# Attention of two batches moved ahead of the expert tiles, in one transformer layer with routed experts on one core

## Chip, cores and metric

One Trainium2 chip, one core of it. The metric is the device time of one execution in microseconds (us), measured for the whole program.

## The reference

Four batches of 1024 tokens with 128 features. `LN` is a layer norm without weights. The layer is attention plus a routed feed-forward layer, both on the normed rows, added to the input.

```
xn = LN(x)
out = x + attention(xn) + ffn(xn)
attention: Q,K,V = xn@wq+bq, xn@wk+bk, xn@wv+bv
           scores = Q K^T / sqrt(128), MASKED where col <= row + 1   (a row sees only later columns)
           softmax(scores) @ V @ wo + bo
ffn(x):    t = rmsnorm(x) * norm_scale ;  g = t @ gate_w.T + gate_b      (32 experts)
           top 4 of g per token, softmax of the 4 -> combine
           h = swiglu(t @ w1[e] + b1[e]) ;  y = h @ w2[e] + b2[e]
           x + sum over the 4 experts of combine * y
```

## The kernel before, in words

All data are fp32. `P` is 128, `BT` is 8 row tiles of 128 tokens per batch, `TILES` is 32. The semaphores are placed by hand and each engine's program is one fixed list, so the order of the calls in each engine's function is the order of the work. The work has three stages.

**Stage 1, routing.** The rows are normed and transposed, the gate logits are made, the top four experts of each token are marked in `member`, and TensorE counts and ranks the members (`count`, `ranks`). VectorE makes a plan of 160 expert tiles of 128 rows from the counts (`make_plan`), TensorE turns it into one row (`plan_to_row`), and `plan_in_row` copies that row to where the engines load registers from it. `addresses(r)` works out where the rows of batch `r` go, and GpSimd scatters the rows of `tt` to `slots` in HBM with 128 indirect DMAs (L443), in eight half batches. `pad_rows_behind` writes a block of zero rows behind each expert, half of it issued by SyncE and half by ScalarE. ScalarE also makes `tt` (`rms_rows`), the base of the result in `xs` (`start_output`), and keeps the ranks (`keep_ranks`).

**Stage 2, the tiles.** 80 pairs of tiles run in one software pipeline: SyncE loads rows to `xg` when GpSimd has dispatched the level that the pair needs, TensorE transposes (L708), multiplies by `w1` (L718) and by `w2` (L727), ScalarE copies `w1` of the expert aside, does the Silu and evicts (the eviction to `ye`, L923, is the last step of a pair), VectorE adds biases and multiplies. SyncE stores `ye` to `ys` in HBM. VectorE also has an `aside(n)` after each pair `n`: `place` (where each token's four rows of `ys` will lie), the token weights, `last_rows` at n = 40, `last_tiles` at n = 46 and `pick_weights` from n = 50. `last_tiles` tells GpSimd which tile each gather must wait for, and GpSimd waits for it before its first gather.

**Stage 3, attention.** `attend(c, r)` handles batch `c` on three engines and starts the projections and the first scores of the next batch `r`. For row tile `i` of eight: scores, row maximum, exponential, transpose, copy, then `values(c, i)`, whose sums lie in one PSUM bank (`o_ps_t`), and `add_attention`, which scales them into `xs`. `comb_T` and `expert_bias` add the `b2` rows, `add_bias` takes them to `xs`. Beside it GpSimd gathers the rows of `ys` with 128 indirect DMAs (L462, 32 groups of four) to a ring of 64 rows (`fetched_row`: `tt` and `fetched_s`), and `sums` (L1292) adds one group at a time to `xs`: group `8c + m` at place `m` of `attend(c)`. A group goes into the ring when the one 16 groups before it has been summed.

The wait ahead of the gathers and the gate of each group:

```python
            pool.wait_ge(last_known, 5)
            for i, (k, h) in enumerate(FETCHES):
...
                pool.wait_ge(tiles_done, tiles_reg)
                if 4 * i >= RING:
                    pool.wait_ge(summed, 4 * i + 4 - RING)
```

Of the kernel before, what the change touches and what calls it, by code (L numbers as in the profile page):

```python
# [13 lines left out]
P = 128  # L14
D = 128
# [28 lines left out]
LEAD = 3  # L44

# [29 lines left out]
def layer(nc, x, wqkv, bq, bk, bv, wo, bo, norm_scale, gate_wT, gate_b, w1, w2, b1, b2, out):  # L75
# [4 lines left out]
    with ctx:  # L80
# [109 lines left out]
        ye = sb("ye", [P, U, D])  # L190

        rank_e = qT[:].rearrange("p (j e) -> p j e", e=E)
        one_row, row_step = kT[:, 0:BLOCKS], kT[:, BLOCKS:2 * BLOCKS]
        start_row = kT[:, 2 * BLOCKS:3 * BLOCKS + 1]
        v_flat = v[:].rearrange("p j d -> p (j d)")
        through = v_flat[:, 0:BLOCKS].rearrange("p (h e) -> p h e", e=E)
        fresh = v_flat[:, BLOCKS:2 * BLOCKS].rearrange("p (h e) -> p h e", e=E)
        hollow = v_flat[:, 2 * BLOCKS:3 * BLOCKS].rearrange("p (h e) -> p h e", e=E).bitcast(I32)
        hit = probT[:, 1, 0:BT * E].rearrange("p (j e) -> p j e", e=E)
        slot = probT[:, 1, BT * E:2 * BT * E].rearrange("p (j e) -> p j e", e=E)  # L200
        full = probT[:, 1, 2 * BT * E:2 * BT * E + BLOCKS + E].rearrange("p (h e) -> p h e", e=E)
# [6 lines left out]
        fetched_s = sb("fetched_s", [P, RING // 2, D])  # L208
# [24 lines left out]
        def rank_ps_of(r):  # L233
            return (rt_ps_t, o_ps_t)[r % 2][:, 0:BT * E].rearrange("p (j e) -> p j e", e=E)

# [61 lines left out]
        def _(sp):  # L297
# [26 lines left out]
            pad_rows_behind(sp, 0, E // 2)  # L324
# [142 lines left out]
        def _(pe):  # L467
# [61 lines left out]
            def comb_T(c):  # L529
                for g in range(2):  # L530
                    upto(pe, p_done, BT * c + 3 + g)
                    for j in range(4):
                        last = pe.transpose(big[0:E + 1, g, 512 + P * j:512 + P * j + P], comb[:, BT * c + 4 * g + j, :],  # L533
                                            ident[:])
                    last.then_inc(ct_ps, 1)

            def expert_bias(c):
                for g in range(2):
                    upto(pe, ct_done, 2 * c + g + 1)
                    for j in range(4):  # L540
                        last = pe.matmul(big[:, g, 512 + P * j:512 + P * j + P],  # L541
                                         combT[:, P * (4 * g + j):P * (4 * g + j + 1)], b2_s[:], start=True, stop=True)
                    last.then_inc(b2_ps, 1)

            def project_qk(r, g):
                for w in range(2):
                    if g == 0:
                        upto(pe, b2_added, 2 * r - 1 + w if r else 0)
                    else:
                        upto(pe, qk_done, 4 * r + 1 + w)  # L550
                    pe.matmul(big[:, w, 512:1024], wqkv_s[:, w, :], xnT[:, r, 512 * g:512 * g + 512],  # L551
                              start=True, stop=True).then_inc(qk_ps, 1)

            def first_qk(g, w):

                if g == 0 and w == 0:
                    pe.wait_ge(ranks_kept, BATCHES)
                    pe.wait_ge(last_known, 2)
                else:
                    upto(pe, qk_done, 2 * g + w - 1)  # L560
                pe.matmul((o_ps_t, rt_ps_t)[w][:], wqkv_s[:, w, :], xnT[:, 0, 512 * g:512 * g + 512],
                          start=True, stop=True).then_inc(qk_ps, 1)

            def first_v(g):
                pe.wait_ge(qk_done, 3 + g)
                for j in range(4):
                    last = pe.matmul((o_ps_t, rt_ps_t)[g][:, P * j:P * j + P],
                                     xnT[:, 0, P * (4 * g + j):P * (4 * g + j + 1)], wvo_s[:], start=True, stop=True)
                last.then_inc(v_ps, 1)

            def project_v(r):
                for g in range(2):
                    upto(pe, pt_done, 12 * r - 12 + (PT_AT[4], 12)[g] if r else 0)
# [21 lines left out]
            def transpose_probs(c, i):  # L595
                upto(pe, p_done, BT * c + i + 1)
                if i == 0:
                    upto(pe, v_done, 2 * c + 2)

                    pe.wait_ge(y_done, PAIRS)  # L600
# [9 lines left out]
            def sum_values(c):  # L610
                upto(pe, acc_done, BT * c)
                for j in range(BT - 1):
                    last = pe.matmul(o_ps_t[:, 0:2], v[:, j, :], ones2[:], start=(j == 0), stop=(j == BT - 2))  # L613
                last.then_inc(vs_ps, 1)

            def values(c, i):
# [3 lines left out]
                else:  # L620
                    upto(pe, acc_done, BT * c + i)
                nb = BT - i
                for j in range(nb):
                    last = pe.matmul(o_ps_t[:, 0:D], probT[:, i % 2, P * j:P * j + P], v[:, i + j, :],  # L624
                                     start=(j == 0), stop=(j == nb - 1 and i < BT - 1))
                if i == BT - 1:
                    last = pe.matmul(o_ps_t[:, 0:D], vs_pad[:], ident[:], start=False, stop=True)
                last.then_inc(o_ps, 1)

            def attend(c, r):  # L630
# [8 lines left out]
                comb_T(c)  # L639
# [6 lines left out]
                expert_bias(c)  # L646
# [90 lines left out]
            for n in range(-T_AHEAD, PAIRS):  # L737
# [4 lines left out]
                if n == PAIRS - 2:  # L742
                    pe.wait_ge(l_done, 2 * PAIRS - 2)
                    scores(0, 0)
                if n == PAIRS - 1:
                    pe.wait_ge(l_done, 2 * PAIRS)
                    scores(0, 1)
# [8 lines left out]
                if 50 <= n < 54:  # L756
                    first_qk((n - 50) // 2, n % 2)
                if 54 <= n < 56:
                    first_v(n - 54)


            pe.wait_ge(weighed, 1)
            for c in range(BATCHES):
# [4 lines left out]
        def _(act):  # L768
# [37 lines left out]
            def qk(c, g, w):  # L806
                upto(act, qk_ps, 4 * c + 2 * g + w + 1)
                bank = (o_ps_t, rt_ps_t)[w][:] if c == 0 else big[:, w, 512:1024]
                act.activation((qT, kT)[w][:, 512 * g:512 * g + 512], bank, ACT.Identity,  # L809
                               bias=(bq_scaled[:, 0:1], bias_s[:, 1:2])[w], scale=(SCALE, 1.0)[w]).then_inc(qk_done, 1)  # L810

            def v_in(r, g):
                upto(act, v_ps, 2 * r + g + 1)
                bank = (o_ps_t, rt_ps_t)[g][:] if r == 0 else mid[:, 1 - g, :]
                act.copy(v[:, 4 * g:4 * g + 4, :], bank.rearrange("p (j d) -> p j d", d=D))\
                   .then_inc(v_done, 1)

            def v_sum(c):
                upto(act, vs_ps, c + 1)
                act.copy(vs_pad[:, P - 2:P], o_ps_t[:, 0:2]).then_inc(vs_done, 1)  # L820
# [16 lines left out]
            def comb_T(c):  # L837
                for g in range(2):
# [3 lines left out]
                    act.copy(combT[:, 512 * g:512 * g + 512], big[0:E + 1, g, 512:1024]).then_inc(ct_done, 1)  # L842

            def attend(c, r):
                probs_T(c, 0)
# [5 lines left out]
                probs_T(c, 2)  # L851
                exps(c, 4)
                probs_T(c, 3)
                comb_T(c)
# [4 lines left out]
                probs_T(c, 6)  # L859
                exps(c, 7)  # L860
# [4 lines left out]
                probs_T(c, 7)  # L865
                if r is not None:
# [17 lines left out]
            rms_rows(2)  # L884
            rms_rows(3)
            pad_rows_behind(act, E // 2, E)
            start_output(1)
            keep_ranks(1)
            start_output(2)
            keep_ranks(2)  # L890
            start_output(3)
            keep_ranks(3)
# [37 lines left out]
            for n in range(-T_AHEAD, PAIRS):  # L930
                if is_pair(n + HW_AHEAD):
                    tile_S(n + HW_AHEAD)
                if n == -W_AHEAD:

                    act.wait_ge(planned, PLAN)
                    act.wait_ge(addressed, addresses_made(BATCHES - 1, 1))
# [12 lines left out]
                if n == 50:  # L949

                    act.wait_ge(placed, BATCHES)
                if 50 <= n < 54:
                    qk(0, (n - 50) // 2, n % 2)
                if 54 <= n < 56:
                    v_in(0, n - 54)


            exps(0, 0)
            for c in range(BATCHES):
# [4 lines left out]
        def _(dve):  # L964
# [120 lines left out]
            def add_attention(c, k):  # L1085
# [4 lines left out]
                if k >= 4:  # L1090
# [7 lines left out]
                dve.scalar_tensor_tensor(xs[:, t, :], o_ps_t[:, 0:D], rden[:, k:k + 1], xs[:, t, :], ALU.mult, ALU.add)\  # L1098
# [3 lines left out]
            def add_bias(c, g):  # L1102
                dve.wait_ge(b2_ps, 2 * c + g + 1)
                if g == 0:
                    dve.wait_ge(acc_done, BT * c + 4)
                    upto(dve, summed, n_sum[0])
                rows = xs[:, BT * c + 4 * g:BT * c + 4 * g + 4, :]
                dve.tensor_tensor(rows, rows, big[:, g, 512:1024].rearrange("p (j d) -> p j d", d=D), ALU.add)\  # L1108
# [186 lines left out]


# [35 lines left out]
            plan_in_row()  # L1332
            addresses(2, 0, BT)
            make_tables()
            addresses(3, 0, BT)
# [32 lines left out]
            def aside(n):  # L1368
# [11 lines left out]
                elif 50 <= n < 50 + 4 * BATCHES:  # L1380
                    pick_weights((n - 50) // 4, (n - 50) % 4)
# [14 lines left out]
            def attend(c, r):  # L1396
                row_max(c, 2)
                sums(8 * c + 0, 8 * c + 0 + 1)
                row_max(c, 3)
                add_attention(c, 0)  # L1400
                sums(8 * c + 1, 8 * c + 1 + 1)
                row_max(c, 4)
                add_attention(c, 1)
                sums(8 * c + 2, 8 * c + 2 + 1)
                row_max(c, 5)
                add_attention(c, 2)
                sums(8 * c + 3, 8 * c + 3 + 1)
                row_max(c, 6)
                add_attention(c, 3)
                sums(8 * c + 4, 8 * c + 4 + 1)  # L1410
                row_max(c, 7)
                add_bias(c, 0)
                add_bias(c, 1)
                sums(8 * c + 5, 8 * c + 5 + 1)
                add_attention(c, 4)
                add_attention(c, 5)
                sums(8 * c + 6, 8 * c + 6 + 1)
                add_attention(c, 6)
                add_attention(c, 7)
                if r is not None:  # L1420
                    row_max(r, 0)
                    row_max(r, 1)
                sums(8 * c + 7, 8 * c + 7 + 1)

            row_max(0, 0)
            row_max(0, 1)
            for c in range(BATCHES):
                attend(c, c + 1 if c + 1 < BATCHES else None)


PAD_READY = 23
# [30 lines left out]
```

## Time and profile before

| | us |
|---|---|
| median of three runs | 413.76 |
| lowest and highest of them | 412.85, 420.57 |
| the profiled execution's own time | 413.79 |
| span of the profiled execution | 412.0 |
| TensorE busy | 323.5 |
| VectorE busy | 281.4 |
| GpSimd busy | 258.9 |
| ScalarE busy | 251.5 |

The span runs from the first to the last instruction; the time of the execution has 1.8 us around it. Starts and lengths in the rows are microseconds from the start of the span. PE is TensorE, DVE VectorE, ACT ScalarE, POOL GpSimd and SP SyncE. An execution is known to some 2%, so a change under that can't be told from none.

### The profile page before, as it was taken

What the parts mean: (1) busy time and instruction counts of PE and PEld (TensorE: products, weight loads), DVE (VectorE), ACT (ScalarE), POOL (GpSimd) and SP (SyncE); (2) the same over time, 40 slices, a digit from 0 to 9 for tenths busy, and PEclk for the clock granted to TensorE, in tenths of its full rate; (3) what the DMA queues carried; (4) which work ended last, traced back from release to release, by engine and by line L of the source; (5) the groups of instructions that cost most, each with busy time, mean ns of one, the idle gap of its engine ahead of it and who ended that gap; (6) DMA issues with size and microseconds to landing.
All of it is one profiled execution on the core that took longest, in us unless ns stands there. A gap on an engine that the chain in (4) does not pass through costs nothing. (4 is left out here: it accounts for less than half of the span.)

```text
span 412.0 us, 8991 instructions
## 1 busy us (share of the span) xinstructions
PE 323.5 (79%) x2181; PEld 270.9 (66%) x2181; DVE 281.4 (68%) x1064; ACT 251.5 (61%) x657; POOL 258.9 (63%) x283
## 2 busy tenths in 40 slices
PE   4674922797898777576889878979899989989963
PEld 2463811687887676566768768848758847856852
DVE  5987677257988785744988997835746556665563
ACT  1559704777888775668779778855445436544520
POOL 4037767777777777776077777777777777770000
PEclk9755685669999998988999999999999999999995
DMA  6999997335574646354455556631112111122110
GB/s 166 416 380 408 403 330 203 111 98 178 166 206 145 192 118 188 101 178 127 119 153 157 157 161 178 174 103 53 51 53 58 51 52 53 53 77 57 52 51 27
DMA packets 72356, 61.83 MB, mean 150 GB/s; under 512 B 9169, under 2 KB 62834, under 8 KB 72050
## 3 DMA queue, kind: packets, MB, share of 16 engines
q1 hardware_dynamic: 61810, 43.42, 33.3%
q0 software_dynamic: 8192, 16.79, 13.8%
q10 hardware_dynamic: 2304, 1.05, 0.9%
q8 instruction: 19, 0.31, 0.4%
q14 instruction: 31, 0.25, 0.2%
HBM read 27.61 MB, written 33.62 MB: 149 GB/s over the span
## 5 line engine op out<-in xcount | busy, mean ns | idle before, releaser
L443 POOL DMA_INDIRECT slots<-tt,pos x128 | 127.7, 998 | 60.3 <-issue 36.3
L718 PE MATMUL big<-prob,probT 128*128 128x128 f32 x640 | 92.3, 291 | 13.5 <-issue 4.3
L718 PEld LDWEIGHTS big<-prob,probT 128*128 128x128 f32 x640 | 84.1, 204 | 19.1 <-ACT prob L899 11.6
L1355 DVE TENSOR_SCALAR prob<-big,b_s 128x128 f32<-128x128 f32 x160 | 55.1, 344 | 43.1 <-PE big L718 36.9
L462 POOL DMA_INDIRECT tt<-ys,back x64 | 65.5, 1023 | 30.3 <-issue 30.0
L462 POOL DMA_INDIRECT fetched_s<-ys,back x64 | 61.4, 959 | 19.5 <-issue 18.9
L727 PE MATMUL mid<-w_s,probT 128*128 x320 | 54.6, 295 | 5.9 <-DVE probT L1365 5.3
L917 ACT COPY probT<-w_s 128x256 f32 x160 | 55.8, 397 | 0.0
L1357 DVE TENSOR_SCALAR prob<-big,b_s 128x128 f32<-128x128 f32 x160 | 54.6, 341 | 0.3
L899 ACT ACTIVATE prob<-big,bias_s 128x256 f32<-128x256 f32 x80 | 37.8, 472 | 25.4 <-PE big L708 24.1
L727 PEld LDWEIGHTS mid<-w_s,probT 128*128 128x128 f32 x320 | 43.7, 197 | 13.3 <-issue 12.5
L624 PE MATMUL o_ps_t<-v,probT 128*128 128x128 f32 x288 | 40.0, 286 | 6.4 <-DVE xs L1098 6.4
L624 PEld LDWEIGHTS o_ps_t<-v,probT 128*128 128x128 f32 x288 | 36.1, 197 | 13.2 <-issue 11.5
L708 PE MATMUL big<-ident,xg 128*128 128x128 f32 x160 | 32.9, 290 | 15.1 <-DMA xg<-slots 14.9
L835 ACT COPY probT<-mid 128x512 f32<-128x512 f32 (+3 forms) x48 | 21.4, 481 | 34.0 <-PE mid L606 29.7
L905 ACT ACTIVATE prob<-prob 128x256 f32<-128x256 f32 x80 | 33.4, 418 | 11.1 <-DVE prob L1355 10.3
L589 PE MATMUL big<-kT,qT 128*128 128x512 f32 (+3 forms) x96 | 36.6, 490 | 1.0 <-ACT kT L809 1.0
L1080 DVE TENSOR_REDUCE neg_m<-big 128x1 f32<-128x1024 f32 (+7 forms) x32 | 24.1, 754 | 18.1 <-PE big L592 18.0
L1365 DVE SCALAR_TENSOR_TENSOR probT<-prob 128x256 f32<-128x256 f32 x80 | 33.1, 414 | 2.4 <-issue 2.4
L923 ACT COPY ye<-mid 128x256 f32<-128x256 f32 x80 | 29.7, 371 | 7.5 <-PE mid L727 6.1
L708 PEld LDWEIGHTS big<-ident,xg 128*128 128x128 f32 x160 | 20.4, 149 | 18.0 <-DMA xg<-slots 17.9
L826 ACT ACTIVATE prob<-big,neg_m 128x1024 f32<-128x1024 f32 (+7 forms) x32 | 23.9, 746 | 8.4 <-DVE neg_m L1080 8.4
(210 smaller groups left out, 461.7 us busy)
## 6 DMA issues: line engine op xcount, KB each, us to landing
ys<-fetched_s SPq DMA_DIRECT2D x4, 2560.0 KB, 24.6
xg<-slots SPq DMA_DIRECT2D x160, 64.0 KB
ys<-ye SPq DMA_DIRECT2D x40, 256.0 KB, 2.3
w_s<-w SPq DMA_DIRECT2D x1, 4096.0 KB, 14.3
xs<-x SPq DMA_DIRECT2D x4, 512.0 KB, 5.1
w_s<-w SPq DMA_DIRECT2D x1, 2048.0 KB, 19.6
slots<-tt,pos POOLq DMA_INDIRECT x128, 4.8
out<-xs SPq DMA_DIRECT2D x8, 256.0 KB, 2.3
```

Source lines behind the costliest of these rows:

```text
L443: pool.indirect_dma_start(slots, bass.IndirectOffsetOnAxis(pos[:, n:n + 1], 0), tt[:, n // K, :], None).then_inc(scattered[h], 16)
L462: pool.indirect_dma_start(fetched_row(4 * i + j), None, ys, bass.IndirectOffsetOnAxis(back[:, n:n + 1], 0))\
L589: last = pe.matmul(big[:, i % 2, a:a + n], qT[:, P * i:P * i + P], kT[:, P * i + a:P * i + a + n], start=True, stop=(a > 0 or i == BT - 1))
L624: last = pe.matmul(o_ps_t[:, 0:D], probT[:, i % 2, P * j:P * j + P], v[:, i + j, :], start=(j == 0), stop=(j == nb - 1 and i < BT - 1))
L708: last = pe.transpose(big[:, n % 2, P * i:P * i + P], xg[:, 2 * pair + i, :], ident[:])
L718: last = pe.matmul(big[:, n % 2, at:at + P], wx[:, n % 2, i, P * w:P * w + P], xgT[:, n % 2, P * i:P * i + P], start=True, stop=True)
L727: last = pe.matmul(mid[:, n % 2, P * i:P * i + P], hw[:, n % 2, P * i:P * i + P], w2_s[:, bass.ds(e * D, D)], start=True, stop=True)
L899: act.activation(xgT[:, s, :], big[:, s, 0:256], ACT.Copy, scale=bias_s[:, 2:3]).then_inc(xg_done, 1)
L905: act.activation(sl[:, s, :], hg[:, s, :], ACT.Silu, scale=ALPHA).then_inc(sl_done, 1)
L917: act.copy(wx[:, n % 2, i, :], w1_s[:, bass.ds(e * (2 * D), 2 * D)]).then_inc(wx_done, 1)
L1355: dve.tensor_scalar(hg[:, s, P * i:P * i + P], big[:, s, at:at + P], b1_s[:, 0, bass.ds(e, 1)], LIMIT, ALU.add, ALU.min).then_inc(g_done, 1)
L1357: dve.tensor_scalar(hl[:, s, P * i:P * i + P], big[:, s, at + P:at + 2 * P], b1_s[:, 1, bass.ds(e, 1)], 1.0 + LIMIT, ALU.add, ALU.min).the ...
```

## The change

- `AHEAD = 2`: `attend(0)` and `attend(1)` run between the plan and the tiles. The projections of batch 0 go between `ranks(1)`, `count(3)` and `plan_to_row`; `scores(0, 0)` goes ahead of `ranks(3)`, `scores(0, 1)` behind it.
- In these two batches there is no `comb_T`, `expert_bias`, `add_bias` and no `sums`. Their biases are made at n = 58, 61, 66 and 69 of the tiles and added at n = 64, 65, 72 and 73. `pick_weights` starts at n = 48.
- In `attend(0)` ScalarE does what it did ahead of the tiles: `keep_ranks(2)`, `keep_ranks(3)`, `rms_rows(2)`, `rms_rows(3)` and `start_output(1)` to `(3)`; VectorE does `make_tables` and `addresses(3)` there.
- From batch 1 on `values` alternates between two PSUM banks.
- All 32 groups of `sums` run beside `attend(2)` and `attend(3)`: 16 in each.
- The plan's work memory moves from `qT`, `kT`, `v` and `probT` to `fetched_s`, and all padding is issued by SyncE.
- The projections of batch 2 take the place of those of batch 0 at n = 50 to 55 of the tiles.

The core of the diff:

```diff
+            project_qk(0, 0)
             count(2)
             ranks(2)
             count(3)
+            project_qk(0, 1)
+            project_v(0)
             plan_to_row()
+            scores(0, 0)
             ranks(3)
+
+            pe.wait_ge(plan_back, 2)
+            scores(0, 1)
+            for c in range(AHEAD):
+                attend(c, c + 1 if c + 1 < AHEAD else None)
...
             def sum_values(c):
-                upto(pe, acc_done, BT * c)
+                if c == 0:
+                    pe.wait_ge(ranks_kept, BATCHES - 1)
...
+            def value_bank(c, i):
+
+                return rt_ps_t if c == 0 else (o_ps_t, rt_ps_t)[i % 2]
...
-                    upto(pe, acc_done, BT * c + i)
+                    upto(pe, acc_done, BT * c + i - (1 if c else 0))
...
+                for c in range(AHEAD):
+                    if n == 58 + 8 * c:
+                        comb_T(c)
+                    if n == 61 + 8 * c:
+                        expert_bias(c)
...
-            for c in range(BATCHES):
+            for c in range(AHEAD, BATCHES):
                 attend(c, c + 1 if c + 1 < BATCHES else None)
```

ScalarE and VectorE, with the new functions:

```diff
+            def aside(m):
+
+                if m == 0:
+                    keep_ranks(2)
+                    rms_rows(2)
+                elif m == 1:
+                    rms_rows(3)
+                elif m == 2:
+                    start_output(1)
+                elif m == 3:
+                    keep_ranks(3)
+                    start_output(2)
+                else:
+                    start_output(3)
...
             def attend(c, r):
+                first = c == 0
+                if first:
+                    aside(0)
                 probs_T(c, 0)
...
+            def beside(c, m):
+
+                if c == 0:
+                    if m == 0:
+                        make_tables()
+                    elif m == 3:
+                        addresses(3, 0, BT)
+                elif c >= AHEAD:
+                    sums(SUMS[c - AHEAD][m], SUMS[c - AHEAD][m + 1])
...
-                elif 50 <= n < 50 + 4 * BATCHES:
-                    pick_weights((n - 50) // 4, (n - 50) % 4)
+                elif 48 <= n < 48 + 4 * BATCHES:
+                    pick_weights((n - 48) // 4, (n - 48) % 4)
+                elif n >= 64 and n % 8 in (0, 1) and (n - 64) // 8 < AHEAD:
+                    add_bias((n - 64) // 8, n % 8)
...
+SUMS = [(0, 1, 3, 5, 7, 9, 11, 13, 16), (16, 18, 20, 22, 25, 28, 32, 32, 32)]
```

## Rows read from the trace of the kernel before

**Rows 1.** Page, part 2: 40 slices of 10.3 us, busy tenths; PEclk granted clock.
```profile
POOL 4037767777777777776077777777777777770000
PEclk9755685669999998988999999999999999999995
```

**Rows 2.** Page, part 5: scatters, the gathers to `tt`, and the tile transposes.
```profile
L443 POOL DMA_INDIRECT slots<-tt,pos x128 | 127.7, 998 | 60.3 <-issue 36.3
...
L462 POOL DMA_INDIRECT tt<-ys,back x64 | 65.5, 1023 | 30.3 <-issue 30.0
...
L708 PE MATMUL big<-ident,xg 128*128 128x128 f32 x160 | 32.9, 290 | 15.1 <-DMA xg<-slots 14.9
```

**Rows 3.** Timeline of GpSimd: last scatter, first gather, last gather.
```profile
192.83 0.96 POOL L443 DMA_INDIRECT slots<-tt,pos  x1 [0.30 <-issue]
204.71 0.98 POOL L462 DMA_INDIRECT tt<-ys,back  x1 [10.92 <-issue]
...
369.49 0.94 POOL L462 DMA_INDIRECT fetched_s<-ys,back  x1 [0.30 <-issue]
```

**Rows 4.** Timeline of VectorE: the last step of `last_tiles`.
```profile
202.31 0.15 DVE L1232 TENSOR_SCALAR needed<-last_tile 1x4 int32<-1x4 int32 x1
```

**Rows 5.** Page, part 6: DMA issues, KB each, median us from issue to landing.
```profile
tt<-ys,back POOLq DMA_INDIRECT x64, 2.5
```

**Rows 6.** Timeline at the end: the seventh `values` of the last batch, last sums.
```profile
403.98 1.20 PE L624 MATMUL o_ps_t<-v,probT 128*128 128x128 f32 x4 [0.83 <-DVE xs L1098]
...
408.17 1.14 DVE L1292 SCALAR_TENSOR_TENSOR xs<-fetched_s,wk,xs 128x128 f32<-128x128 f32 x4
```

**Rows 7.** Evictions of pairs 0, 16, 39, 47 and 79 to `ye`, timeline of ScalarE.
```profile
88.88 0.37 ACT L923 COPY ye<-mid 128x256 f32<-128x256 f32 x1 [0.38 <-PE mid L727]
...
121.89 0.37 ACT L923 COPY ye<-mid 128x256 f32<-128x256 f32 x1
...
180.97 0.37 ACT L923 COPY ye<-mid 128x256 f32<-128x256 f32 x1 [0.38 <-PE mid L727]
...
202.68 0.37 ACT L923 COPY ye<-mid 128x256 f32<-128x256 f32 x1
...
272.62 0.37 ACT L923 COPY ye<-mid 128x256 f32<-128x256 f32 x1 [1.69 <-PE mid L727]
```

**Rows 8.** Timeline of stage 1: last count, the plan's row, start of the last ranks.
```profile
53.54 0.37 PE L508 MATMUL big<-member,ones_bf 128*128 128x64 bf16 x8
...
65.03 0.68 DVE L1160 CAST plan_row<-big 1x512 int32<-1x512 f32 x1 [0.30 <-PE big L482]
...
71.39 5.00 PE L519 MATMUL o_ps_t<-member,ones_bf 128*128 128x256 bf16 x24 [6.47 <-ACT qT L804]
```

**Rows 9.** One period of attention: windows; PE, PEld, DVE, ACT, POOL, clock, DMA.
```profile
343.26:377.18 33.92, 31.73 (x203) 24.28 (x204) 20.30 (x61) 16.25 (x37) 20.77 (x22) 1.00 0.22 61
```

**Rows 10.** The chain that ended last, inside that period: start, us, what.
```profile
352.64 0.87 PE big L533 x8
...
358.69 1.98 PE big L541 x16
...
362.73 1.14 DVE xs L1292 x4
...
364.32 1.29 DVE xs L1108 x2
...
367.67 0.91 PE o_ps_t L624 x6
368.57 0.88 PE big L551 x2
```

**Rows 11.** Timeline of ScalarE: one `rms_rows`, start, us from first start to last end.
```profile
30.62 3.17 ACT L790 ACTIVATE tt<-xs,rms_shift,rms_scale 128x128 f32<-128x128 f32 x8
```

**Rows 12.** Timeline: the slowest gather, and VectorE beside it.
```profile
232.60 2.20 POOL L462 DMA_INDIRECT tt<-ys,back  x1 [0.31 <-issue]
232.76 1.22 DVE L1268 TENSOR_TENSOR xn<-xn,comb 128x1024 f32<-128x1024 f32 x1
```

More of the change, by code:

```diff
@@ L44 @@
 LEAD = 3
+AHEAD = 2
 T_AHEAD, W_AHEAD, H_AHEAD, HW_AHEAD = 4, 3, 2, 1
@@ L190, in layer @@
         ye = sb("ye", [P, U, D])
[L192 to L201, printed above, removed]
+        fetched_s = sb("fetched_s", [P, RING // 2, D])
+        early = fetched_s[:].rearrange("p t d -> p (t d)")[:, 4 * D:]
+        rank_e = early[:, 0:TILES * E].rearrange("p (j e) -> p j e", e=E)
+        at = TILES * E
+        one_row, row_step = early[:, at:at + BLOCKS], early[:, at + BLOCKS:at + 2 * BLOCKS]
+        start_row = early[:, at + 2 * BLOCKS:at + 3 * BLOCKS + 1]
+        at += 3 * BLOCKS + 1
+        through = early[:, at:at + BLOCKS].rearrange("p (h e) -> p h e", e=E)
+        fresh = early[:, at + BLOCKS:at + 2 * BLOCKS].rearrange("p (h e) -> p h e", e=E)
+        hollow = early[:, at + 2 * BLOCKS:at + 3 * BLOCKS].rearrange("p (h e) -> p h e", e=E).bitcast(I32)
+        at += 3 * BLOCKS
+        hit = early[:, at:at + BT * E].rearrange("p (j e) -> p j e", e=E)
+        slot = early[:, at + BT * E:at + 2 * BT * E].rearrange("p (j e) -> p j e", e=E)
+        full = spare[:, 2 * BLOCKS:3 * BLOCKS + E].rearrange("p (h e) -> p h e", e=E)
         xgT = prob[:, 0, 0:512].rearrange("p (s n) -> p s n", s=2)
@@ L610, in sum_values @@
             def sum_values(c):
-                upto(pe, acc_done, BT * c)
+                if c == 0:
+                    pe.wait_ge(ranks_kept, BATCHES - 1)
+                else:
+                    pe.wait_ge(acc_done, BT * c)
+                if c == 1:
+                    pe.wait_ge(ranks_kept, BATCHES)
+                if c == AHEAD:
+                    pe.wait_ge(b2_added, 2 * AHEAD)
                 for j in range(BT - 1):
-                    last = pe.matmul(o_ps_t[:, 0:2], v[:, j, :], ones2[:], start=(j == 0), stop=(j == BT - 2))
+                    last = pe.matmul(value_bank(c, 0)[:, 0:2], v[:, j, :], ones2[:], start=(j == 0), stop=(j == BT - 2))
                 last.then_inc(vs_ps, 1)
@@ L638, in attend @@
                 scores(c, 4)
-                comb_T(c)
+                if c >= AHEAD:
+                    comb_T(c)
                 values(c, 1)
@@ L645, in attend @@
                 scores(c, 6)
-                expert_bias(c)
+                if c >= AHEAD:
+                    expert_bias(c)
                 values(c, 3)
@@ L756, in _ @@
                 if 50 <= n < 54:
-                    first_qk((n - 50) // 2, n % 2)
+                    next_qk((n - 50) // 2, n % 2)
                 if 54 <= n < 56:
-                    first_v(n - 54)
-            pe.wait_ge(weighed, 1)
-            for c in range(BATCHES):
+                    next_v(n - 54)
+                for c in range(AHEAD):
+                    if n == 58 + 8 * c:
+                        comb_T(c)
+                    if n == 61 + 8 * c:
+                        expert_bias(c)
+            for c in range(AHEAD, BATCHES):
                 attend(c, c + 1 if c + 1 < BATCHES else None)
@@ L851, in attend @@
                 probs_T(c, 2)
+                if first:
+                    aside(1)
                 exps(c, 4)
                 probs_T(c, 3)
-                comb_T(c)
+                if first:
+                    aside(2)
+                if c >= AHEAD:
+                    comb_T(c)
                 probs_T(c, 4)
@@ L859, in attend @@
                 probs_T(c, 6)
+                if first:
+                    aside(3)
                 exps(c, 7)
@@ L865, in attend @@
                 probs_T(c, 7)
+                if first:
+                    aside(4)
                 if r is not None:
@@ L883, in _ @@
             keep_ranks(0)
[L884 to L887, printed above, removed]
+            for g in range(2):
+                for w in range(2):
+                    qk(0, g, w)
+            v_in(0, 0)
+            v_in(0, 1)
             keep_ranks(1)
[L889 to L892, printed above, removed]
+            exps(0, 0)
+            for c in range(AHEAD):
+                attend(c, c + 1 if c + 1 < AHEAD else None)
+            act.wait_ge(o_ps, BT * AHEAD)
             def tile_X(n):
@@ L948, in _ @@
                     act.activation(lg[:], lg[:], ACT.Exp).then_inc(weighing, 1)
-                if n == 50:
-                    act.wait_ge(placed, BATCHES)
                 if 50 <= n < 54:
-                    qk(0, (n - 50) // 2, n % 2)
+                    qk(AHEAD, (n - 50) // 2, n % 2)
                 if 54 <= n < 56:
-                    v_in(0, n - 54)
-            exps(0, 0)
-            for c in range(BATCHES):
+                    v_in(AHEAD, n - 54)
+                for c in range(AHEAD):
+                    if n == 58 + 8 * c:
+                        comb_T(c)
+            exps(AHEAD, 0)
+            for c in range(AHEAD, BATCHES):
                 attend(c, c + 1 if c + 1 < BATCHES else None)
@@ L1089, in add_attention @@
                 upto(dve, summed, n_sum[0])
-                if k >= 4:
+                if k >= 4 and c >= AHEAD:
                     dve.wait_ge(b2_added, 2 * c + 2)
@@ L1294, in sums, with attend @@
                 n_sum[0] = 4 * i1
+            def beside(c, m):
+                if c == 0:
+                    if m == 0:
[4 more added lines that the diff above has]
+                    sums(SUMS[c - AHEAD][m], SUMS[c - AHEAD][m + 1])
+            def attend(c, r):
+                row_max(c, 2)
+                beside(c, 0)
+                row_max(c, 3)
+                add_attention(c, 0)
+                beside(c, 1)
+                row_max(c, 4)
+                add_attention(c, 1)
+                beside(c, 2)
+                row_max(c, 5)
+                add_attention(c, 2)
+                beside(c, 3)
+                row_max(c, 6)
+                add_attention(c, 3)
+                beside(c, 4)
+                row_max(c, 7)
+                if c >= AHEAD:
+                    add_bias(c, 0)
+                    add_bias(c, 1)
+                beside(c, 5)
+                add_attention(c, 4)
+                add_attention(c, 5)
+                beside(c, 6)
+                add_attention(c, 6)
+                add_attention(c, 7)
+                if r is not None:
+                    row_max(r, 0)
+                    row_max(r, 1)
+                beside(c, 7)
             moments(0, 1)
@@ L1332, in _ @@
             plan_in_row()
+            row_max(0, 0)
             addresses(2, 0, BT)
-            make_tables()
-            addresses(3, 0, BT)
+            row_max(0, 1)
+            for c in range(AHEAD):
+                attend(c, c + 1 if c + 1 < AHEAD else None)
             assert n_address[0] == addresses_made(BATCHES - 1, 1)
@@ L1393, in _ @@
                 aside(n)
[L1396 to L1427, printed above, removed]
+            row_max(AHEAD, 0)
+            row_max(AHEAD, 1)
+            for c in range(AHEAD, BATCHES):
                 attend(c, c + 1 if c + 1 < BATCHES else None)
+SUMS = [(0, 1, 3, 5, 7, 9, 11, 13, 16), (16, 18, 20, 22, 25, 28, 32, 32, 32)]
 PAD_READY = 23
```

76 lines of the change are left out of this document (44 added, 32 removed).

## The prediction

> **What bounds the kernel now.** I read the slices first, then GpSimd's groups and timeline, then the evictions of the pairs, then one period of attention and the chain. The slices show three stages: routing to about 77 us, tiles to 273 us, attention to 412 us. GpSimd is at work in nearly every slice but has four empty ones at the end [rows 1]. TensorE is the busiest engine, and in an attention period it works 31.7 of 33.9 us [rows 9]; the chain that ended last runs through attention, mostly on TensorE. That invites the thought that the kernel is a sum of TensorE work, and that attention fits into tile waits. The view that decides this change is another one: GpSimd's list. It makes 128 scatters, waits 10.9 us, and makes 128 gathers from 204.71 to 370.43 us [rows 2, 3]. The gathers are 165.7 us of work in one piece, 1.29 us each (0.95 busy and 0.30 of issue for most). Their start isn't set by GpSimd, but by `last_tiles`, the step behind pair 46 on VectorE: it ends at 202.46 and the first gather begins 2.25 later [rows 3, 4]. When the gathers end, 41.6 us of span are left. This distance is the slack of the gather chain. The question is whether the change keeps it.
>
> **What must follow the last gather.** In the new order VectorE's place 5 of `attend(3)` holds groups 28 to 31. Group 31 lands 2.5 us after its last gather [rows 5]; its four sums take 1.14 [rows 6] with 0.1 around them. Behind them stand `add_attention` 4 and 5 (0.6 each, from the 0.16 and 0.35 us instructions and their gaps), then 6 and 7. With two banks `values(6)` starts when 4 is added and `values(7)` when 5 is, but each takes 1.2 us on a clock that has fallen by then, as `values(6)` does now [rows 6]; so some 4.1 us from the sums to the last addition. The store and the end take 2.7 us: from 409.31, where the last sum ends now, to 412.0 [rows 6]. Together 2.5 + 1.2 + 4.1 + 2.7 = 10.5 us. So the gathers may move back by 41.6 - 10.5 = 31.1 us at no cost. Each us beyond that is a us of the result.
>
> **How far `last_tiles` moves back: stage 1.** `project_qk(0, 0)` is two matrix products of 0.88 us at the full clock [rows 10], put ahead of `count(2)`, where TensorE has no idle time and the clock is partly half: 1.8 to 3.5 us, and the plan waits for `count(3)`, which ends at 53.91 now [rows 8]. I take 2.5. `project_qk(0, 1)` and `project_v(0)` (1.8 + 1.8, double at the half clock) lie in the 8.7 us in which TensorE waits for the plan, so they cost nothing; if that cover were gone, up to 3 us. The plan's row begins at 65.03 [rows 8] and so at 67.5. `scores(0, 0)` (2.1 to 4.1), the last ranks (6 at the half clock, as now [rows 8], 3 at the full one) and `scores(0, 1)` (1.8 to 3.5) stand ahead of `attend(0)` on TensorE, which starts it at 77.5 (75 to 81). All 32 paddings on SyncE take some 22 us (16 of them take 11 on each of two engines now) and end near 81; `xg` isn't wanted before 135 and the padding not before the last dispatch, so nobody waits for that, and ScalarE is rid of its 16.
>
> **`attend(0)`.** A period is 33.9 us with the next batch's projections and scores [rows 9]. Out of it go `comb_T` (0.87), `expert_bias` (1.98) [rows 10] and the detour over VectorE between `values(4)` and `values(5)`: 1.14 of sums and 1.29 of biases [rows 10], which with the waits around them leave TensorE some 4 us less idle. That gives 27. ScalarE gets five runs of eight rows, `rms_rows(2)` and `(3)` and `start_output(1)` to `(3)`, of 3.2 us each [rows 11]: 16 us. It was busy 16.3 us of a period [rows 9], so it now has 32, in a list where it alternates with TensorE: `exps(4)`, `exps(7)` and `qk(1, 1, 1)` stand behind a run each. Following the list through with these lengths I find `exps(4)` at 90, `exps(7)` at 102, the first scores of batch 1 at 109 and its transposes at 115: 37.5 us (31 to 42). `make_tables` (3.2) and `addresses(3)` (2.1) on VectorE lie beside ScalarE's runs.
>
> **`attend(1)`** has nobody to prepare. The last batch now takes 30.0 us from its first transposes to its last values; less 2.9 of biases, 4.3 of the detour and 1.3 at the end for the second bank is 21.5 (20 to 24). It ends at 136.5.
>
> **The tiles up to pair 47.** From the first transposes to the first eviction it is 12.2 us now, 2.0 of them VectorE's and ScalarE's wait for the last addresses and part at the half clock [rows 1]; I take 10.5 (9 to 12), so pair 0 is out at 147, where it is out at 88.88 now [rows 7]: 58 later. Now the tiles wait for rows that GpSimd hasn't dispatched yet (TensorE 14.9 us over the tiles [rows 2], the longest from 157 to 199 us). GpSimd's scatters don't move, and end at 193.8 [rows 3], when pair 22 is out: a pair needs its level far later than it comes, so this wait goes. The first 16 pairs, hardly disturbed, take 33.0 us, 2.06 each; pairs 39 to 47 take 21.7 because of the two exponentials and their table loads [rows 7], 1 to 2 of it from the half clock. So pair 47 comes 39 x 2.06 + 20.6 = 101 us after pair 0 (97 to 106) instead of 113.8. This is what the early attention gives back before `last_tiles`: 12.8 us.
>
> **The sum.** `last_tiles` moves by 58.1 - 12.8 = 45.3, the gathers start at 250 and, at 165.7 us, end at 415.7. 415.7 + 10.5 gives a span of 426.2, and with the 1.8 us around it 428. TensorE's attention isn't late: pair 79 now comes 69.9 us after pair 47 [rows 7], with 5.7 of biases more at 324; `attend(2)` begins near 328 and has 18 us of sums instead of 9, 36 us; `attend(3)` reaches its place 5 near 390 and stands there until 418. The gathers' own gates: a group needs tiles as late behind `last_tiles` as now, but for those 6 us, and only the first waits now; group 16 needs the sums of group 0, which come at about 331, and GpSimd is there at 333. That is a close tie: if those sums come late, all the rest moves with them, up to 7 us.
>
> **A rule and a row.** The slowest gather, 2.20 us, lies beside a `TENSOR_TENSOR` with two inputs in SBUF [rows 12]; two others of 1.8 and 2.1 lie beside the same line. The Trainium skill (SBUF — State Buffer, "Who interferes with whom") says that such an instruction takes only the shared read interface, which it infers does no harm to the making of descriptors; 128 gathers at 1.25 us are 160, and the run would end at 422.5. The trace does not agree, and the picks still lie in the run, so I keep 165.7.
>
> **Rivals.** (1) **The gathers aren't the end.** If they kept ahead (a shift under 31 us, or groups that go faster), the end would be attention's: 328 + 36 + 34 + 4, less 3 for the banks, 2.7 and 1.8: 403, faster by 2.6%. For it speaks that the chain now is all TensorE; against it that `last_tiles` still stands behind pair 46 and that nothing shortens 128 gathers. It needs an early attention of 45 us, not 59. (2) **The shift is 35 to 39, not 45**: full clock from the start, `attend(0)` at 31 and the tiles at 97. Then 418 to 422, within 2%, no faster. (3) **The ring closes** at group 16, or the half clock, granted for most of 69 to 86 us now [rows 1], holds through much of `attend(0)`: 433 to 438. This slower case is my forecast's own mechanism with a second wait.
>
> **How the numbers follow.** 0.75 for the gathers ending so late that the result is over 422 (rival 3 has 0.15 of it), 0.17 for rival 2 and its like, 0.08 for rival 1. The forecast is 428. All bounds of the terms at once give 412 to 445; as they don't fall together, the range is 414 to 438. The profiled execution (413.79) stands at the median (413.76). 2% is about what a measurement of this kernel can tell.
>
> **What would show it.** GpSimd's first gather near 250 and its last near 415, with a gap of some 55 us behind the scatters; VectorE's waits in `attend(3)` ending with the landing of gathers; hardly any wait of the tile transposes for `xg`; pair 0 at 147. I am wrong if the gathers end over 20 us before the span does, or if `attend(1)` ends before 125 or after 145.

## The result: 3.95% slower, and the profile after

The changed kernel takes 428.94 us (median of 4 runs, 426.02 to 430.56), the kernel before 413.31 beside it: a ratio of 1.040 with a 95% interval of 1.032 to 1.047. The forecast was 428, in a range of 414 to 438. The profiled execution took 427.79 us with a span of 426.0.

The page of the changed kernel: parts 1 and 2, the groups that answer to [rows 2], and part 4.

```profile
PE 318.4 (75%) x2181; PEld 266.1 (62%) x2181; DVE 280.1 (66%) x1064; ACT 250.4 (59%) x656; POOL 259.6 (61%) x283
...
PE   4555949966996888988986989888997979950101
...
POOL 4047677777777777770000057877777777777770
PEclk9765898997998699999998899999998999995555
...
PE 15%; POOL 8%; issue 4%; DVE 2%; DMA 1%; ACT 1%; POOLq 0%; SPq 0%; DVEq 0%
...
L464 POOL DMA_INDIRECT slots<-tt,pos x128 | 125.6, 981 | 60.3 <-issue 36.6
L483 POOL DMA_INDIRECT tt<-ys,back x64 | 68.5, 1070 | 75.7 <-issue 74.2
...
L1369 DVE SCALAR_TENSOR_TENSOR xs<-fetched_s,wk,xs 128x128 f32<-128x128 f32 x64 | 17.8, 347 | 28.1 <-DMA fetched_s<-ys,back 27.8
L758 PE MATMUL big<-ident,xg 128*128 128x128 f32 x160 | 32.2, 285 | 5.2 <-DMA xg<-slots 3.9
```

Every engine has as much work as before, TensorE 5 us less. The row of TensorE now thins out in the last four slices (`0101`), while GpSimd's, which had four empty slices at its end [rows 1], is full to the last but one, with its empty slices in the middle. The chain that ended last has 8% of GpSimd, which had none. The tile transposes wait 3.9 us for `xg` instead of 14.9 [rows 2].

GpSimd's timeline of the changed kernel, which answers to [rows 3]: last scatter, first gather, last gather.

```profile
190.35 1.40 POOL L464 DMA_INDIRECT slots<-tt,pos  x1 [0.30 <-issue]
248.26 0.98 POOL L483 DMA_INDIRECT tt<-ys,back  x1 [56.51 <-issue]
...
415.64 0.95 POOL L483 DMA_INDIRECT fetched_s<-ys,back  x1 [0.30 <-issue]
```

VectorE's timeline of the changed kernel: the end of `last_tiles` (answers to [rows 4]), the last groups of sums and what follows them.

```profile
245.86 0.15 DVE L1309 TENSOR_SCALAR needed<-last_tile 1x4 int32<-1x4 int32 x1
...
408.14 1.14 DVE L1369 SCALAR_TENSOR_TENSOR xs<-fetched_s,wk,xs 128x128 f32<-128x128 f32 x4 [3.37 <-DMA fetched_s<-ys,back]
413.19 1.14 DVE L1369 SCALAR_TENSOR_TENSOR xs<-fetched_s,wk,xs 128x128 f32<-128x128 f32 x4 [3.92 <-DMA fetched_s<-ys,back]
418.16 1.14 DVE L1369 SCALAR_TENSOR_TENSOR xs<-fetched_s,wk,xs 128x128 f32<-128x128 f32 x4 [3.83 <-DMA fetched_s<-ys,back]
...
422.61 0.35 DVE L1175 SCALAR_TENSOR_TENSOR xs<-rt_ps_t,rden,xs 128x128 f32<-128x128 f32 x1
```

A group is summed as soon as it lands, then VectorE waits 3.9 us for the next: the pace of the last groups is GpSimd's, five us a group. The last sums end at 419.30, the last addition at 422.96, the span at 426.0.

ScalarE's timeline of the changed kernel: the eviction of pair 0 (answers to the first of [rows 7]).

```profile
144.47 0.37 ACT L1004 COPY ye<-mid 128x256 f32<-128x256 f32 x1 [0.38 <-PE mid L777]
```

Pair 0 is out 55.6 us later than before; pair 47 at 246.24, 43.6 later; pair 79 at 319.74, 47.1 later. The tiles gave back 12.0 us up to pair 47.

### The profile page after: what moved, and what is told of

Read it like the earlier page. It is cut to its first block and busy times, and to the rows that moved or that the text cites. A ratio compares the mean times of both kernels' runs of the same rounds, so it can differ in the third digit from the quotient of the medians.

```text
span 426.0 us, 8962 instructions
## 1 busy us (share of the span) xinstructions
PE 318.4 (75%) x2181; PEld 266.1 (62%) x2181; DVE 280.1 (66%) x1064; ACT 250.4 (59%) x656; POOL 259.6 (61%) x283
## 5 line engine op out<-in xcount | busy, mean ns | idle before, releaser
L464 POOL DMA_INDIRECT slots<-tt,pos x128 | 125.6, 981 | 60.3 <-issue 36.6
L483 POOL DMA_INDIRECT tt<-ys,back x64 | 68.5, 1070 | 75.7 <-issue 74.2
L768 PE MATMUL big<-prob,probT 128*128 128x128 f32 x640 | 91.0, 288 | 12.6 <-issue 4.5
L768 PEld LDWEIGHTS big<-prob,probT 128*128 128x128 f32 x640 | 82.7, 201 | 18.4 <-ACT prob L980 10.6
L637 PE MATMUL mid<-ident,prob 128*128 128x128 f32 x144 | 23.0, 289 | 29.5 <-ACT prob L878 29.5
L619 PE MATMUL big<-kT,qT 128*128 128x512 f32 (+3 forms) x96 | 39.6, 523 | 3.0 <-ACT kT L862 3.0
L637 PEld LDWEIGHTS mid<-ident,prob 128*128 128x128 f32 x144 | 17.3, 149 | 33.7 <-ACT prob L878 33.0
L1369 DVE SCALAR_TENSOR_TENSOR xs<-fetched_s,wk,xs 128x128 f32<-128x128 f32 x64 | 17.8, 347 | 28.1 <-DMA fetched_s<-ys,back 27.8
```

The lines of the kernel that those rows point to most:

```text
L464: pool.indirect_dma_start(slots, bass.IndirectOffsetOnAxis(pos[:, n:n + 1], 0), tt[:, n // K, :], None).then_inc(scattered[h], 16)
L483: pool.indirect_dma_start(fetched_row(4 * i + j), None, ys, bass.IndirectOffsetOnAxis(back[:, n:n + 1], 0))\
L619: last = pe.matmul(big[:, i % 2, a:a + n], qT[:, P * i:P * i + P], kT[:, P * i + a:P * i + a + n], start=True, stop=(a > 0 or i == BT - 1))
L637: last = pe.transpose(mid[:, m, P * (j % 4):P * (j % 4) + P], prob[:, i % 2, P * j:P * j + P], ident[:])
L768: last = pe.matmul(big[:, n % 2, at:at + P], wx[:, n % 2, i, P * w:P * w + P], xgT[:, n % 2, P * i:P * i + P], start=True, stop=True)
```

## The experiments

All ratios are to the kernel before, run beside each kernel on the same chip.

**Delay the gathers alone.** The kernel before with one wait more, until 60 pairs are out (b_hold60) or 66 (b_hold66, the same line with 66):

```diff
             pool.wait_ge(last_known, 5)
+            pool.wait_ge(y_done, 60)
```

> The kernel before, with the gathers held back until pair 59 is out (a wait on the count of evicted pairs ahead of the first gather); nothing else is changed. If the gather chain has 31 us of slack, as the prediction says: pair 59 is out at 231.9 in the trace of before, the first gather starts near 232.5 instead of 204.7, the last ends near 398, and the span stays at 412 (time 414, within 1%). Rival (every delay of the gathers costs, because sums then wait all through attention): about 28 us more, 441.

Measured: 413.72 us, ratio 0.998 (0.993 to 1.003). The first gather is 29.7 us later than before, the last ends at 397.2, and no sum waits for one:

```profile
234.41 0.98 POOL L463 DMA_INDIRECT tt<-ys,back  x1 [41.22 <-ACT ye L924]
...
396.24 0.95 POOL L463 DMA_INDIRECT fetched_s<-ys,back  x1 [0.30 <-issue]
```

> The kernel before, with the gathers held back until pair 65 is out at 245.8. The first gather starts near 246.2, 41.5 us later than now and nearly where the changed kernel has it; the last ends near 412. If only the slack of 31 us protects the end: 10 us more than before, some 424 (the order of before has only one bank for the values, so up to 426). If it is the early attention or the denser sums that cost time in the changed kernel and not the gathers: no change, 414.

Measured: 420.31 us, ratio 1.011 (1.008 to 1.014). From GpSimd's timeline of b_hold66, first and last gather, and VectorE's last sums:

```profile
248.07 1.17 POOL L463 DMA_INDIRECT tt<-ys,back  x1 [54.56 <-ACT ye L924]
...
408.37 0.94 POOL L463 DMA_INDIRECT fetched_s<-ys,back  x1 [0.30 <-issue]
...
410.88 1.14 DVE L1293 SCALAR_TENSOR_TENSOR xs<-fetched_s,wk,xs 128x128 f32<-128x128 f32 x4 [0.90 <-DMA fetched_s<-ys,back]
```

30 us of delay cost nothing and 43 cost 6.8 us of the profiled span (4.7 between the medians), with the attention where it was. So the gathers have a slack. In the order of before only one group and no addition stands behind the last gather, so its slack is larger than that of the new order: the last gather ends 38.9 us later than before and the last sums, at 412.0, only 2.7 later, which makes the slack 36 us. The run of gathers also took 161.2 us instead of 165.7 (below). That leaves 2.7 us of the 10 expected as the cost of the gathers. The other 4 us lie between the last store, issued at 412.04 and landed 2.3 us later, and the end of the span at 418.8, where before and after have 2.7 to 3.0; no row says what they are.

**Halve the gathers.** The changed kernel with two gathers in each group:

```diff
-                for j in range(4):
+                for j in range(2):
                     n = K * (4 * h + j) + k
...
-                    dve.wait_ge(fetched[i], 16 * 4)
+                    dve.wait_ge(fetched[i], 16 * 2)
...
-                        dve.scalar_tensor_tensor(xs[:, t, :], fetched_row(4 * i + j), wk[:, t, k:k + 1], xs[:, t, :],
+                        dve.scalar_tensor_tensor(xs[:, t, :], fetched_row(4 * i + j % 2), wk[:, t, k:k + 1], xs[:, t, :],
```

> The changed kernel, with two gathers instead of four in each group; the sums of the other two row tiles of a group read the first two tiles' rows again, so half the gathered rows are left out of the result. All waits and sums stay. If the run of 128 gathers sets the end: the gathers end before 375 and the end falls to that of attention, some 403 (398 to 408), 6% less than the changed kernel. If the denser sums or VectorE's load in the last two batches set it: over 420.

Measured: 398.50 us, ratio 0.959 (0.954 to 0.964). The last gather ends at 374.2 and no sum waits for one; the span is 395.3:

```profile
373.18 1.01 POOL L483 DMA_INDIRECT fetched_s<-ys,back  x1 [0.30 <-issue]
```

The tiles and the sums are those of the changed kernel (pair 79 is out at 319.81 as against 319.74). So its whole loss is the gathers, and with half of them gone its order is 4% faster than before. The denser sums cost nothing that shows. This run also tells where the gathers begin to bind. What follows the last gather took 9.4 us in the changed kernel and the run of gathers 168.3, so a span of 395.3 has room for a first gather up to 217.6. By this estimate a shift of the start of 13 us is free, beyond it each us eats a us of the gain, and from 30 us on (412.0 less the same two terms) the kernel is slower than before.

**One batch ahead.** The changed kernel with one batch of attention ahead of the tiles, so that the shift stays under the break-even of the prediction:

```diff
-AHEAD = 2
+AHEAD = 1
...
-SUMS = [(0, 1, 3, 5, 7, 9, 11, 13, 16), (16, 18, 20, 22, 25, 28, 32, 32, 32)]
+SUMS = [(0, 1, 2, 4, 5, 7, 8, 9, 11), (11, 12, 14, 15, 17, 18, 19, 20, 21), (21, 22, 24, 25, 26, 27, 29, 31, 32)]
```

> The changed kernel with AHEAD = 1: one batch of attention ahead of the tiles, 11, 10 and 11 groups of sums beside the other three. last_tiles then comes some 30 us earlier than in the changed kernel, the first gather near 218, the last ends near 386, which is 26 us ahead of the end of before. If the prediction's break-even (a shift of 31 us) holds, the gathers are no longer last, the tiles still hardly wait for dispatched rows, and the time is some 400 (395 to 406), 3% less than before. Rival (early attention costs more than the tile waits give back, whatever the gathers do): 414 or more.

Measured: 395.99 us, ratio 0.954 (0.951 to 0.957). The page of a_one, part 2, and its timeline of GpSimd:

```profile
PE   3764985993688897988968998889969799989962
...
POOL 4027767777777777777400778777777777777770
...
216.82 0.98 POOL L483 DMA_INDIRECT tt<-ys,back  x1 [25.07 <-issue]
...
382.93 0.94 POOL L483 DMA_INDIRECT fetched_s<-ys,back  x1 [0.30 <-issue]
```

The first gather comes 12.1 us later than before, under the break-even of 31 and just under the 13 of the estimate above. TensorE's transposes wait 6.0 us for `xg`. TensorE's row is full to the end, no sum waits for a gather, and the chain that ended last is 22% TensorE and has no GpSimd in it.

**The second bank.** a_one with one bank for the values:

```diff
-            return rt_ps_t if c == 0 else (o_ps_t, rt_ps_t)[i % 2]
+            return rt_ps_t if c == 0 else o_ps_t
...
-                    upto(pe, acc_done, BT * c + i - (1 if c else 0))
+                    upto(pe, acc_done, BT * c + i)
```

> The kernel with one batch ahead, but with one PSUM bank for the values of batches 1 to 3 as before, instead of two in turn. It tells how much of that kernel's 4.6% is the second bank. By the periods of the trace: 1 to 2 us a batch and 1.3 at the end, so 396 becomes 400 (398 to 404). If the second bank were the whole gain and the early attention none: 410 or more.

Measured: 401.85 us (398.30 to 404.37), ratio 0.967 (0.958 to 0.975). So of the 4.6% about 1.3 come with the second bank. The other 3.3 come with the rest of the change; that they are the early attention's and not the moved padding's or the other small moves' is argued, as no run takes those apart. TensorE's wait for `xg`, down from 14.9 to 6.0 us, speaks for the early attention.

**Start the gathers early.** The changed kernel with `last_rows_T` at n = 34, `last_rows` at 35, `last_rows_in_row` at 36, `last_tiles` at 38 and the second step of the token weights at 36:

> The changed kernel (two batches ahead) with last_tiles at n = 38 instead of 46 of the tiles, and last_rows at 35 instead of 40: GpSimd may begin its gathers some 22 us earlier, near 225. If the start of the gathers alone set the end, 22 us less, 407. The theory has a second limit behind the first: group 16 can't be gathered before group 0 has been summed, which is at 328.8 in the changed kernel, in the first place of attend(2), and GpSimd came there at 335. So 16 groups of 5.03 follow 329 at the earliest, the last gather ends near 410 and the time is 422 (420 to 425).

Measured: 425.54 us, ratio 1.019 (1.011 to 1.028), just above the 420 to 425 expected. The ratio is two points under that of the changed kernel, the median 3.4 us, the profiled span 0.2 us; so the early start gained far less than its 22 us. The gathers of a_gate that waited longest:

```profile
229.80 0.98 POOL L483 DMA_INDIRECT tt<-ys,back  x1 [38.07 <-issue]
...
259.62 0.95 POOL L483 DMA_INDIRECT tt<-ys,back  x1 [2.39 <-SPq L378]
283.69 1.30 POOL L483 DMA_INDIRECT tt<-ys,back  x1 [19.30 <-SPq L378]
...
415.40 0.94 POOL L483 DMA_INDIRECT fetched_s<-ys,back  x1 [0.30 <-issue]
```

They start 18.5 us earlier, and give it back at 283.69: line 378 is where SyncE counts the tiles that have landed in `ys`, and the seventh group needs nearly the last ones. I had left this wait out. The last gather is where it was, 415.4 as against 415.6. Part of that is this execution: its tiles run 2.4 us behind those of the changed kernel (pair 0 out at 146.86 and pair 79 at 322.17, as against 144.47 and 319.74), and the gate moves with them.

**Order the gathers by their tiles.** a_gate with:

```diff
-FETCHES = [(k, h) for k in range(K) for h in range(HALVES - 1)] + [(k, HALVES - 1) for k in range(K)]
+FETCHES = ([(k, h) for h in range(6) for k in range(2)] + [(0, 6), (1, 6)] + [(k, h) for k in (2, 3) for h in range(7)]
+           + [(k, HALVES - 1) for k in range(K)])
```

and the list `needed` written in the same order.

> The changed kernel with the early last_tiles of a_gate, and the groups of gathers in the order in which their tiles come out: for the two lowest of each token's four rows half batch by half batch up to the sixth, then the rest. In a_gate GpSimd stood 19.3 us ahead of its seventh group, which needs the tiles of nearly the whole stage while groups with earlier tiles stood behind it, and the early start gave nothing. With this order 12 groups run from 230 to 291 without such a wait. What is left is the ring: group 16 waits until group 0 is summed, at 329.7, so the last gather ends near 330 + 16 x 5.03 = 410.5 instead of 416.4. Expected: 420 (418 to 423) where a_gate has 425.5. If the ring were no limit, 405 or less; if the order doesn't matter, 425.

Measured: 424.71 us (420.39 to 428.06), ratio 1.027 (1.019 to 1.035), above the 418 to 423 expected; the profiled execution, the fastest of the four, took 420.39. GpSimd's waits in it:

```profile
296.37 0.94 POOL L484 DMA_INDIRECT fetched_s<-ys,back  x1 [1.51 <-SPq L379]
325.67 0.94 POOL L484 DMA_INDIRECT tt<-ys,back  x1 [14.64 <-issue]
...
408.25 0.94 POOL L484 DMA_INDIRECT fetched_s<-ys,back  x1 [0.30 <-issue]
```

The wait for tiles is gone, and now GpSimd stands 14.6 us ahead of group 16, until the first sums of `attend(2)`, which end at 324.90: the ring. From there 16 groups end 83.5 us later, and the span with 418.6. By the trace the ring is the last limit. The span is 7.2 us under that of a_gate, but most of this isn't the order. In a_gate the sums of group 0 end 4.8 us later:

```profile
328.52 1.13 DVE L1369 SCALAR_TENSOR_TENSOR xs<-tt,wk,xs 128x128 f32<-128x128 f32 x4
```

The tiles of a_gate_order are out 5.2 (pair 0) to 6.4 us (pair 79) ahead of those of a_gate, and the order of the gathers can't move pair 0, which is out long before the first of them. That leaves 1 to 2.4 us for the order in these two traces. The medians show no gain on a_gate, and the interval overlaps that of the changed kernel, so a gain by the order is not shown.

**Take the large VectorE instructions away.** The changed kernel with three of four `pick_weights` replaced:

```diff
+                if b > 0:
+                    dve.wait_ge(picking, 4 * b + m)
+                    dve.tensor_scalar(wk[:, rows, :], comb[:, rows, 0:K], 1.0 / ALPHA, None, ALU.mult).then_inc(picking, 1)
+                    return
```

> The changed kernel with the four steps of pick_weights of batches 1 to 3 replaced by small instructions on 32 columns (these batches' weights are left out of the result). It takes away 9 of 12 large VectorE instructions beside the first gathers. If the two-input instructions on 1024 columns hold GpSimd's gathers up, the run of gathers goes from 168 us to 163 and the end comes with it, 424 instead of 429; the tiles behind pair 48 get some 8 us shorter but the gathers' start doesn't move. If the gathers are not held up by them, the run stays at 168 and the time at 429 or, by the ring, falls by under 2.

Measured: 429.84 us, ratio 1.033 (1.025 to 1.042). The run of gathers is 165.6 us instead of 168.3, half of what I expected, and it started 3.9 us later, with pair 47 out at 250.1 and not 246.2. Pair 0 is out at the same time in both; in between, the tile transposes wait 8.2 us for `xg` over the tiles where they waited 3.9. The edit doesn't explain that. For the time this run is inconclusive. For the gathers it says more. One instruction of the changed kernel and the gather beside it, from its timelines:

```profile
251.39 2.19 POOL L483 DMA_INDIRECT tt<-ys,back  x1 [0.31 <-issue]
...
251.54 1.22 DVE L1345 TENSOR_TENSOR xn<-xn,comb 128x1024 f32<-128x1024 f32 x1
```

The picks have eight such `TENSOR_TENSOR` and four `TENSOR_REDUCE` of the same length, which read one input. In the changed kernel five of the eight lie beside a gather of 1.54 to 2.20 us, in the kernel before three of the eight (1.83 to 2.20); the gathers beside the others took at most 1.23, and those beside a `TENSOR_REDUCE` at most 1.07. a_nopick has two gathers over 1.5 us, both beside batch 0's picks, and b_hold66, whose gathers begin behind the picks, has none. So these instructions hold gathers up in some cases; what decides which is not shown.

**Both.** a_one with the early `last_tiles` of a_gate.

> The kernel with one batch ahead and last_tiles at n = 38: gathers may begin some 20 us earlier. In the kernel with one batch ahead no sum waited for a gather, so if the gathers are off its path, as the theory says, nothing is gained: 396 (394 to 398). If the gathers still set its end, some 10 us or more less.

Measured: 393.25 us (392.67 to 399.52), ratio 0.944 (0.934 to 0.953), an interval that overlaps with a_one's (0.951 to 0.957), and 1 us under the 394 to 398 expected. The first gather is at 197.6 and 19 us earlier than in a_one, and the span is 391.4 instead of 393.3. This is the lowest time of all, but not shown to be under a_one's.

## Why the prediction held, step by step

- **What bounds it.** The forecast's claim was that the gathers, off the path with slack, would become the path. b_hold60 and b_hold66 show the slack, a_half and a_one that the loss goes when the gathers end early.
- **The slack, 31 us.** Right as the shift at which the new order falls behind the kernel before: what follows the last gather took 9.4 us, which makes it 32 for the end of the last gather and, with the longer run of gathers, 30 for the start of the first. It is not the shift from which the gathers bind in the new order, which is 13 by a_half. For the old order the slack is larger, 36; b_hold66 lost 7 where I wrote 10.
- **Stage 1** came out 5 us shorter than forecast, in part by luck. I took 2.5 us for `project_qk(0, 0)` ahead of `count(2)`. The last count ends at 54.15 instead of 53.91 [rows 8], but the two executions ran at different clocks: from 49 to 52 us the granted clock was 0.50 in the trace of before and 1.00 in that of the changed kernel. The projections themselves kept TensorE for 1.8 us (49.32 to 51.12). b_hold60, which has the order of before in this stage, was at 1.00 there too, and its last count ends at 52.58, 1.6 us ahead of the changed kernel's. `attend(0)` began at 72.65 and not at 77.5. The last ranks took 2.8 us and not 5.0 [rows 8]: in the trace of before TensorE stood idle for 6.5 us ahead of them and the clock was at its lower level, 1.2 GHz (0.51 from 71 to 76 us), here scores ran ahead of them and it was at its upper level (1.00 from 67.8 us). The start isn't fixed either. Of the five traces with this order up to there, `attend(0)` began at 72.48 to 72.84 in three (the changed kernel, a_half and a_gate_order), at 74.52 in a_nopick and at 76.72 in a_gate, whose granted clock was 0.52 and 0.50 from 49 to 52 us. The timeline of the changed kernel:

```profile
49.32 1.96 PE L577 MATMUL big<-xnT,wqkv_s 128*128 128x512 f32 x4
...
53.78 0.37 PE L529 MATMUL big<-member,ones_bf 128*128 128x64 bf16 x8
...
67.82 2.78 PE L540 MATMUL o_ps_t<-member,ones_bf 128*128 128x256 bf16 x24
...
72.65 1.04 PE L637 MATMUL mid<-ident,prob 128*128 128x128 f32 x8
```

- **`attend(0)`**: 39.2 us (to the first transposes of batch 1 at 111.86) where I had 37.5. ScalarE's runs hold TensorE where I said, and there the clock falls (0.83 from 100 to 112 us): the first scores of batch 1 take 3.63 us at 104.10, where `scores(0, 1)` took 1.75. **`attend(1)`**: 20.8 for 21.5. The fill of the tiles, first transposes to first eviction: 10.5 for 10.5. The 1.3 us between the last values and these transposes were not in the sum.
- **The tiles** from pair 0 to 47: 101.8 us for 101.
- **`last_tiles`** moved by 43.6 us for 45.3; the gathers took 168.3 us for 165.7. What follows the last gather's end took 9.4 for 10.5. So the closeness of 426.0 to 426.2 is luck, a sum of errors of up to 5 us that cancel.
- **The ring tie**: GpSimd reached group 16 at 334.97, the sums of group 0 ended at 328.8. It was no wait, by 6 us.
- **Rival 1** is what remains when the gathers are halved: 398.5 for 403. Rival 2's way (a smaller shift) is a_one. Rival 3 did not come: the ring was no wait, and the granted clock in `attend(0)` was 0.83 or more. The prediction left out that an earlier start would be given back at the tiles (a_gate).
- **The rule.** The Trainium skill (SBUF — State Buffer, "Who interferes with whom") infers that a `tensor_tensor` with both inputs in SBUF does no harm to the making of descriptors. The runs do not agree: five of eight in the changed kernel lie beside a gather of 1.54 to 2.20 us instead of 0.94. The run of gathers took 168.3 us; in b_hold66, where no gather lies beside such an instruction, it took 161.2.

## What to carry to other kernels

An engine that is idle at the end of the trace may still own the longest unbroken run: take the time from what releases it, add its run and what must follow, and compare the slack with every shift of the releaser. The slack against the end of the kernel before tells where a move of work ahead of such a releaser turns from a gain into a loss. It stops paying earlier, where the engine's run comes to set the new, shorter end (13 us here, against 30). So the amount to move (one batch, not two) comes out of this sum. When a start is brought forward, look for the next gates of the same queue, each with its own row: here the tiles, then the ring. And when two traces are compared, look first whether the stages that the edit doesn't touch took the same time: here they differed by up to 6 us, as much as some of the effects.

## What the runs showed of the hardware

- An indirect gather on GpSimd takes 0.94 us with 0.30 of issue. Beside a VectorE instruction with two inputs of 128 x 1024 fp32 in SBUF it took 1.54 to 2.20 in five cases of eight (changed kernel), beside one-input instructions of the same length 0.94 to 1.07. One of 1.80 us, at 361.64 in the changed kernel, and one of 2.67, at 359.81 in a_gate_order, lay beside sums of 128 x 128, which have two inputs too; most sums did no harm.
- The granted clock of the same stretch of the same program differs between executions: 0.50 from 49 to 52 us in the trace of before, 1.00 in that of b_hold60, whose edit comes much later.
- From the last store to the end of the span it was 2.7 us in the kernel before, 3.0 in the changed one, 4.5 in a_one and 6.8 in b_hold66. What sets it stays open.
